# A vision layer without a setup block: weights split where they are first needed, and three reorderings inside the attention step

## The edit

The setup block is gone. Its loads, centring and splits move into phase A: the embedding matrix and image 0 are loaded first, and the query/key/value and projection matrices are centred and split by DVE at the end of step 0. The mixture weights are loaded in step 2 and split in 13 pieces (9 of w1 and w3, 3 of w2, 1 of the gate), one a step, from step 6 on ACT and step 7 on DVE. Inside the step, PE does the row transposes of the normed hidden rows ahead of the second half of the first query/key transposes; ACT does both last exponents ahead of the oT copy; DVE forms the output's remainder before the mean of the hidden rows.

```diff
-            weights = [(qkv_f, qkv_hi, qkv_lo, w_qkv), (lin_f, lin_hi, lin_lo, w_lin),
-                       (proj_f, proj_hi, proj_lo, w_proj), (gate_f, gate_hi, gate_lo, w_gate),
-                       (w13_f, w13_hi, w13_lo, w13), (w2_f, w2_hi, w2_lo, w2)]
-            tailed = [qkv_f, proj_f, gate_f]
-            others = [(id32, ident), (biascls, bias_cls), (gbias, gate_bias), (bef4, before4), (bef8, before8)]
-
+            weights = [(lin_f, w_lin), (qkv_f, w_qkv), (proj_f, w_proj), (w13_f, w13), (w2_f, w2), (gate_f, w_gate)]
+            consts_a = [(id32, ident), (biascls, bias_cls)]
+            consts_b = [(gbias, gate_bias), (bef4, before4), (bef8, before8)]
...
-            with nc.Block() as block:
-                @block.sync
-                def _(sp):
-                    for n, (f, _, _, dram) in enumerate(weights):
-                        sp.dma_start(f[:], dram).then_inc(w_loaded[n], 16)
-                    for tile, dram in others:
-                        sp.dma_start(tile[:], dram).then_inc(consts_loaded, 16)
-                    sp.wait_ge(consts_loaded, 16 * len(others))
-
-                @block.scalar
...
-                @block.vector
-                def _(dve):
-                    dve.wait_ge(w_loaded[0], 16)
-                    for k in range(2):
-                        qk = qkv_f[:, k, 0:2 * C].rearrange("p (h d) -> p h d", d=D)
-                        dve.tensor_reduce(qk_mean[:, k, :], qk, AX.X, ALU.add).then_inc(w_centred, 1)
-                    dve.wait_ge(w_centred, 2)
-                    dve.tensor_scalar(qk_mean[:], qk_mean[:], 1.0 / D, None, ALU.mult).then_inc(w_lo_done, 1)
-                    dve.wait_ge(w_lo_done, 1)
-                    for k in range(2):
-                        qk = qkv_f[:, k, 0:2 * C].rearrange("p (h d) -> p h d", d=D)
-                        mean = qk_mean[:, k, :].unsqueeze(2).broadcast_to([128, 2 * HEADS, D])
-                        last = dve.tensor_tensor(qk, qk, mean, ALU.subtract)
-                    last.then_inc(w_centred, 1)
-                    for n, (f, hi, lo, _) in enumerate(weights):
-                        dve.wait_ge(w_hi_done, n + 1)
...
+            def load_weight(n):
+                tile, dram = weights[n]
+                sp.dma_start(tile[:], dram).then_inc(w_loaded[n], 16)
+
             def step(k):
+                if k.c == 2:
+                    for n in (W_13, W_2, W_GATE):
+                        load_weight(n)
+                    for tile, dram in consts_b:
+                        sp.dma_start(tile[:], dram).then_inc(consts_b_loaded, 16)
                 if k.back(5).active():
                     store(k.back(5))
                 if k.back(-3).active():
                     load(k.back(-3))
 
-            for n in range(3):
-                load(Index(0, n))
+            load_weight(W_LIN)
+            load(Index(0, 0))
+            load_weight(W_QKV)
+            for tile, dram in consts_a:
+                sp.dma_start(tile[:], dram).then_inc(consts_a_loaded, 16)
+            load(Index(0, 1))
+            load_weight(W_PROJ)
+            load(Index(0, 2))
             run(step)
+            sp.wait_ge(consts_b_loaded, 16 * len(consts_b))
...
                 if part == 0:
                     pe.wait_ge(xlo_done, n.times(2, 2))
+                    if n.c == 0:
+                        pe.wait_ge(lin_split, 1)
...
                 if n4.active():
                     attend(n4, 1)
+                if n2.active():
+                    if n2.c == 0:
+                        pe.wait_ge(consts_a_loaded, 16 * len(consts_a))
+                    pe.wait_ge(xnorm_done, n2.times(1, 1))
+                    if reached(n2.times(2)):
+                        pe.wait_ge(qknorm_done, n2.times(2))
+                    transpose_tokens(x_feat, xnorm, xT_done)
                 if n3.active():
                     if n5.active():
                         pe.wait_ge(onorm_done, n5.times(2, 2))
                     transpose_qk(n3, 0, 1)
-                if n2.active():
-                    pe.wait_ge(xnorm_done, n2.times(1, 1))
-                    if reached(n2.times(2)):
-                        pe.wait_ge(qknorm_done, n2.times(2))
-                    transpose_tokens(x_feat, xnorm, xT_done)
                 if n1.active():
                     embed(n1, 1)
...
+            def attention_weights():
+                act.wait_ge(w_loaded[W_LIN], 16)
+                act.activation(lin_hi[:], lin_f[:], ACT.Copy, scale=SW).then_inc(lin_hi_done, 1)
+                act.wait_ge(w_centred, 4)
+                act.activation(qkv_hi[:], qkv_f[:], ACT.Copy, scale=SW).then_inc(qkv_hi_done, 1)
+                act.wait_ge(w_loaded[W_PROJ], 16)
+                act.activation(proj_hi[:], proj_f[:], ACT.Copy, scale=SW).then_inc(proj_hi_done, 1)
+
+            def mixture_piece(i):
+                if i < NE:
+                    if i == 0:
+                        act.wait_ge(w_loaded[W_13], 16)
+                    hi, f = w13_hi[:, :, i], w13_f[:, :, i]
+                elif i < NE + NE // 3:
+                    if i == NE:
+                        act.wait_ge(w_loaded[W_2], 16)
+                    three = slice(3 * (i - NE), 3 * (i - NE) + 3)
+                    hi, f = w2_hi[:, three], w2_f[:, three]
+                else:
+                    act.wait_ge(w_loaded[W_GATE], 16)
+                    hi, f = gate_hi[:], gate_f[:]
+                act.activation(hi, f, ACT.Copy, scale=SW).then_inc(piece_hi_done, 1)
...
                 if n4.active():
                     exponent(n4, 2, 0)
+                    exponent(n4, 2, 1)
                     oT_copy(n4, 1)
-                    exponent(n4, 2, 1)
                 if n2.active():
                     xT_out(n2)
...
                 if n2.active():
                     qT_copy(n2, 0)
-
+                if 0 <= k.c - FIRST_PIECE < PIECES:
+                    mixture_piece(k.c - FIRST_PIECE)
+
+            attention_weights()
+            act.wait_ge(consts_set, 1)
             run(step)
...
+            def remainder(lo, hi, f):
+                return dve.scalar_tensor_tensor(out=lo, in0=f, scalar=SW, in1=hi, op0=ALU.mult, op1=ALU.subtract)
+
+            def tailed_split(hi, lo, f, done):
+
+                remainder(lo[:, 0], hi[:, 0], f[:, 0])
+                dve.tensor_copy(lo[0:64, 1], hi[0:64, 1])
+                dve.memset(lo[64:128, 1], 0.0)
+                remainder(hi[64:128, 1], hi[64:128, 1], f[64:128, 1]).then_inc(done, 1)
+
+            def attention_weights():
+                dve.wait_ge(w_loaded[W_QKV], 16)
+                for k in range(2):
+                    qk = qkv_f[:, k, 0:2 * C].rearrange("p (h d) -> p h d", d=D)
+                    dve.tensor_reduce(qk_mean[:, k, :], qk, AX.X, ALU.add).then_inc(w_centred, 1)
+                dve.wait_ge(w_centred, 2)
+                dve.tensor_scalar(qk_mean[:], qk_mean[:], 1.0 / D, None, ALU.mult).then_inc(w_centred, 1)
+                dve.wait_ge(w_centred, 3)
+                for k in range(2):
+                    qk = qkv_f[:, k, 0:2 * C].rearrange("p (h d) -> p h d", d=D)
+                    mean = qk_mean[:, k, :].unsqueeze(2).broadcast_to([128, 2 * HEADS, D])
+                    last = dve.tensor_tensor(qk, qk, mean, ALU.subtract)
+                last.then_inc(w_centred, 1)
+                dve.wait_ge(qkv_hi_done, 1)
+                tailed_split(qkv_hi, qkv_lo, qkv_f, qkv_split)
+                dve.wait_ge(proj_hi_done, 1)
+                tailed_split(proj_hi, proj_lo, proj_f, proj_split)
+
+            def mixture_piece(i):
+                dve.wait_ge(piece_hi_done, i + 1)
+                if i < NE:
+                    hi, lo, f = w13_hi[:, :, i], w13_lo[:, :, i], w13_f[:, :, i]
+                    remainder(lo[:, 0], hi[:, 0], f[:, 0])
+                    dve.tensor_copy(lo[0:64, 1, 0, :], hi[0:64, 1, 0, :])
+                    dve.tensor_copy(lo[64:128, 1, 1, :], hi[64:128, 1, 1, :]).then_inc(piece_copied, 1)
+                    dve.wait_ge(piece_copied, i + 1)
+                    remainder(hi[64:128, 1], hi[64:128, 1], f[64:128, 1]).then_inc(pieces_split, 1)
+                elif i < NE + NE // 3:
+                    three = slice(3 * (i - NE), 3 * (i - NE) + 3)
+                    remainder(w2_lo[:, three], w2_hi[:, three], w2_f[:, three]).then_inc(pieces_split, 1)
+                else:
+                    tailed_split(gate_hi, gate_lo, gate_f, pieces_split)
...
                 for t in range(2):
                     dve.bn_stats(stats[:, t, :], h[q][:, t, :]).then_inc(stats_done, 1)
+
+            def hidden_mean(n):
                 dve.wait_ge(stats_done, n.times(2, 2))
                 settle(dve, settled)
...
                 if n5.active():
                     o_out(n5, 1)
+                if 0 <= k.c - FIRST_PIECE - 1 < PIECES:
+                    mixture_piece(k.c - FIRST_PIECE - 1)
                 if n3.active():
...
                 if n5.active():
 ```

(45 more changed lines are left out.)

## The program it belongs to

```python
h = concat([cls_token, patchify(x) @ W_lin.T + b_lin])       # 64 images x 197 tokens x 192
# attention, 12 heads of 16
q, k, v = split(layernorm(h) @ qkv_weight.T)
q = head_norm(q) * D ** -0.5; k = head_norm(k)
h = h + (softmax(q @ k.T) @ v) @ proj_weight.T
# mixture of 8 experts and a shared one, on layernorm(h)
w, idx = gate(y, gate_weight, gate_bias)                      # 2 groups of 4, then 2 experts
h = h + sum_e cw[:, e] * ((silu(y @ w1[e].T) * (y @ w3[e].T)) @ w2[e].T) \
      + (silu(y @ sw1.T) * (y @ sw3.T)) @ sw2.T
```

## The kernel as it stood

| | |
|---|---|
| median of 3 runs | 1811.99 us |
| profiled execution, own time | 1810.96 us |
| its span | 1809.2 us |
| busy: PE, DVE, ACT, POOL | 1704.5 (94%), 1297.7 (72%), 978.8 (54%), 336.6 us (19%) |
| PE busy in 0 to 35 us | 0.11 us |
| PE busy in 320 to 520 us (phase A) | 194.54 us |
| DVE and ACT busy in 320 to 520 us | 133.57 and 120.54 us |
| PE busy in 1100 to 1300 us (phase B) | 200.00 us |
| setup: DVE centring, two reductions, scale, two subtractions | 1.01, 0.19, 1.03 us |
| setup: ACT qkv_hi, lin_hi; DVE lin_lo | 1.16, 1.15; 1.36 us |
| setup: DVE first qkv_lo, w13 remainders (two) | 0.76; 2.56 and 2.56 us |
| TensorE's first instruction at | 34.88 us |
| DVE forms h of image 0 at | 40.88 us |
| one steady step: PE's row transposes; ACT's xT_hi at | 609.83 us; 610.60 us |

### One profiled run, no edit

How to read it: one execution, slowest core, us unless ns; L and a number is a source line. 1 busy time by engine, 2 the same in 40 slices (tenths; PEclk the granted TensorE clock), 3 DMA queues, 4 the chain that set the end, 5 groups by cost and what they waited for, 6 DMA issues and landing times. The chain is left out here.

```text
span 1809.2 us, 45442 instructions
## 1 busy us (share of the span) xinstructions
PE 1704.5 (94%) x17682; PEld 1172.8 (65%) x17682; DVE 1297.7 (72%) x3626; ACT 978.8 (54%) x2079; POOL 336.6 (19%) x402
## 2 busy tenths in 40 slices
PE   1899999999999999999999859999999999999998
PEld 1677777777777777777777535555565555555555
DVE  4566666666666666666666448888888888888887
ACT  2466656656655655566666534545545454545453
POOL 1000000000000000000000014343434444343433
PEclk9999999999999999999999969999999999999999
DMA  6232333322223332233330010101010000001000
GB/s 203 62 72 72 73 72 73 72 66 68 69 71 73 72 70 69 72 72 73 72 72 19 15 39 19 36 18 36 19 37 27 28 28 27 28 27 35 17 18 16
DMA packets 40866, 95.26 MB, mean 53 GB/s; under 512 B 4491, under 2 KB 17454, under 8 KB 40526
## 3 DMA queue, kind: packets, MB, share of 16 engines
q1 hardware_dynamic: 31438, 72.89, 12.9%
q0 software_dynamic: 9216, 19.47, 7.0%
HBM read 92.44 MB, written 19.37 MB: 62 GB/s over the span
## 5 line engine op out<-in xcount | busy, mean ns | idle before, releaser
L598 ACT ACTIVATE prob<-ps_sc 99x792 f32<-99x792 f32 x384 | 317.3, 827 | 56.4 <-PE ps_sc L440 56.4
L1259 POOL TENSOR_TENSOR in_lo<-inner,in_hi 128x512 f16<-128x512 f32 (+1 forms) x225 | 257.6, 1145 | 433.6 <-ACT act L1046 433.2
L1192 DVE SCALAR_TENSOR_TENSOR acc<-ps_y,comb,acc 128x192 f32<-128x192 f32 (+1 forms) x700 | 242.0, 408 | 0.3 <-PE ps_y L988 0.3
L1054 ACT ACTIVATE in_hi<-inner 128x512 f16<-128x512 f32 (+1 forms) x225 | 140.3, 623 | 181.3 <-DVE inner L1174 181.3
L1046 ACT ACTIVATE act<-ps_h 128x512 f32<-128x512 f32 (+1 forms) x225 | 131.7, 585 | 189.7 <-PE ps_h L972 189.7
L1174 DVE SCALAR_TENSOR_TENSOR inner<-ps_h,act 128x512 f32<-128x512 f32 (+1 forms) x225 | 153.8, 683 | 103.3 <-ACT act L1046 99.6
L383 PE MATMUL ps_hid<-lin_hi,x_hi 128*99 128x192 f16 x768 | 191.0, 249 | 39.0 <-DVE x_lo L661 34.9
L986 PE MATMUL ps_y<-w_hi,in_hi 128*128 128x192 f16 (+1 forms) x900 | 223.9, 249 | 4.0 <-DVE acc L1192 2.6
L987 PE MATMUL ps_y<-w_lo,in_hi 128*128 128x192 f16 (+1 forms) x900 | 221.4, 246 | 0.0
L988 PE MATMUL ps_y<-w_hi,in_lo 128*128 128x192 f16 (+1 forms) x900 | 221.4, 246 | 0.0
L807 POOL DMA_DIRECT2D x_hi<-xp x64 | 34.0, 532 | 915.4 <-PE ps_hid L385 893.7
(11 more groups left out here) (156 smaller groups left out, 3658.6 us busy)
## 6 DMA issues: line engine op xcount, KB each, us to landing
xin<-xp SPq DMA_DIRECT2D x64, 594.0 KB, 4.4
x_hi<-xp POOLq DMA_DIRECT2D x64, 297.0 KB, 4.0
hidden_dram<-h SPq DMA_DIRECT2D x64, 147.0 KB
hin<-hidden_dram SPq DMA_DIRECT2D x24, 384.0 KB, 3.0
out<-acc SPq DMA_DIRECT2D x24, 384.0 KB, 2.3
w_f<-w SPq DMA_DIRECT2D x1, 2304.0 KB, 9.9
hidden_dram<-h SPq DMA_DIRECT2D x64, 0.8 KB
w_f<-w SPq DMA_DIRECT2D x1, 864.0 KB, 11.9
```

Source lines behind the costliest of these rows:

```text
L598: act.activation(prob[quad][:, places].rearrange("p h m s -> p h (m s)"), ps_sc[0:TR, places, 0:2 * SLOTS], ACT.Exp, scale=D ** -0.5 / (SQ ...
L1192: last = dve.scalar_tensor_tensor(out=acc[p][0:R, t, :], in0=ps_y[half_no][0:R, u * C:(u + 1) * C], scalar=comb[p][0:R, t, e:e + 1], in1=b ...
L1259: pool.tensor_tensor(in_lo[b][:, 0:N], inner[b][:, 0:N], in_hi[b][:, 0:N], ALU.subtract).then_inc(inlo_done, 1)
```

## A guess before measuring

Until 34.88 us TensorE waits while DVE works through the weights; then TensorE bounds the attention half at about 15.35 us a step. 1812 - 18 (start) - 14 - 5 (waits) = 1775 us, range 1762 to 1789.

## Measured

Faster: a run takes 2.7% less time than it did.

The kernel after takes 1763.64 us (median of 4 executions, 1759.49 to 1764.90), the kernel before 1812.47 us (median of 4): a ratio of 0.973, 95% interval 0.971 to 0.975, or 48.8 us less. The forecast was 1775 us, 37 us less, in a range of 1762 to 1789. The profiled execution took 1764.90 us with a span of 1763.0 us.

What follows compares the result with a forecast made beforehand.

Steps and rivals of the forecast that it cites:

- The start: Before the first product: with the setup barrier gone, first matmul about 22 us sooner, h of image 0 18 us net.
- The wait ahead of the first query product: TensorE's steady-step wait for xT_lo: xT_lo ends about 0.25 us sooner, the 0.22 us wait goes, 14 us.
- The wait ahead of the projection: TensorE's 0.18 us wait for onT_lo ends, up to 12 us; residual about 0.2 us later, so 5 us counted.
- The 13 pieces: Mixture weight splits: under 1 us of DVE each, in idle time ahead of the kT and oT copies.
- The other side, 1818 us: Reordered DVE queue limits, kT copy and residual each holding TensorE 0.4 us a step; loads contend; slower, chance 0.03.

## Looking back

### Why the prediction was right in sign and range, and too small by 12 us

The main cause of the gain is the order of the step, and the start is the smaller part: the three reorderings alone, with the setup block kept, took the kernel from 1811.9 to 1778.0 us, 34 us of the 48.8. They take two waits of TensorE, of 0.38 and 0.34 us, out of each of 64 steps, give 0.21 us back at a third place, and shorten the step from 15.38 to 14.82 us. The removal of the setup block is worth 13 to 14 us: 12.6 us by itself (1809.7 to 1797.1), and 1778.0 less 1763.6 = 14.3 us on top of the reorderings.

- **The start: the first matmul about 22 us sooner, h of image 0 at about 23 us, 18 us net.** The marks came near the forecast: VectorE's first x_lo at 9.05 us (10 to 13 forecast), TensorE's first product 24.3 us sooner (34.89 to 10.57), h of image 0 at 22.46 us, 18.4 us sooner. What stands before that product is image 0 and the embedding matrix, which the forecast called the projection matrix. The term was nevertheless too large, since the filling of the pipeline behind it was slower: from h of image 0 to h of image 4 the kernel after took 53.7 us, the kernel before 50.7. TensorE sat idle for 7.43 us while VectorE split the attention weights, and the granted clock stood at 0.50 (its lower level of 1.2 GHz) from 20 to 30 us. The Trainium skill, "TensorE: Matmul & The Clock Gate", Part 1, says that the array is throttled by default and that activity releases it; the clock of 0.50 after the idle 7.43 us agrees. With the setup removal alone TensorE was idle there for 6.98 us, but the clock was full from 30 us on, the filling took 50.9 us and the execution 1792.6 us, where others of that kernel took 1798.8 and 1798.9 us. In the kernel after the clock was 0.82 in 30 to 35 us, 0.86 and 0.80 in the next two stretches of 5 us, and 0.72 in 50 to 55 us. The 3 us more go with these low stretches after 30 us; why they come in some executions stays open. The order of the step is not shown to be their cause: from 18.2 to 19.0 us, before any reordered instruction, the clock was already 0.50 in the kernel after and 1.00 with the setup removal alone.
- **The wait ahead of the first query product: 14 us from the idle column's 0.22 us a step.** The mechanism was right, the size was not. It was 0.38 us a step: the distance between starts fell from 0.64 to 0.26 us, some 24 us over 64 steps. The step that failed is the reading of the idle column (the idle time that the profile gives before an instruction) as the whole wait; that column starts at the drawn end of the transposes, which are drawn 0.42 us long where the next product can start after 0.25 us. The forecast had xT_lo end 0.25 us sooner; it ended 0.38 us sooner. With ScalarE's order alone put back (the oT copy between the two last exponents) the full 0.38 us returned and the kernel took 1785.5 us. With TensorE's order alone put back (the row transposes behind the query/key transposes) 0.15 us returned and it took 1769.7 us. So the exponent ahead of the oT copy is what carries it, and the earlier row transposes only help once it is out of the way.
- **The wait ahead of the projection: up to 12 us, 5 counted, since the residual comes later.** Both directions were right. The wait was 0.34 us and not 0.18 (the same reading), and the later residual gave back 0.21 us, near the 0.2 us of the forecast. Net 0.13 to 0.17 us a step, 8 to 11 us; with VectorE's order alone put back (the mean of the hidden rows ahead of the output's remainder) the kernel took 1771.5 us, 7.8 us more.
- **The 13 pieces in which the mixture weights are split lie in idle time.** Nearly: while they run, nine steps of the kernel after take 14.94 us in place of 14.82, 1.1 us in all. With the setup removal alone, so with the old orders of the step, they cost nothing: its steps were 15.38 us there too.
- **The other side, 1818 us, did not come.** In it the reordered queue of VectorE holds TensorE for 0.4 us a step, with the kT copy and with the residual, and contended loads give back most of the start. The residual holds it for 0.21 us, and no wait for the kT copy shows between 120 and 900 us. The price of 1818 us fits 0.4 us a step in all (26 us, and 17 us of the start lost). Held 0.4 us at each of the two places, as the forecast says, the kernel would have lost 51 us and come to about 1843 us.

In sum, 18 + 14 + 5 = 37 us was forecast, and 18.4 - 2.9 + 32.4 - 1.0 - 0.7 = 46.2 us came between the profiled spans. (The medians lie 48.8 us apart: the profiled execution of the kernel after was the slowest of its four, and that of the kernel before lay 1.5 us under its median.) The start was 2.5 us too high (15.5 for 18), the two waits 13 us too low (32.4 for 19). That the total stayed in the range is owed in part to misses of opposite sign.

### What to carry to other kernels

Size a short repeated wait on TensorE from start to start, against a place in the trace where what follows the same instructions waits for nothing, and not from the idle column: here 0.22 us stood for 0.38 us and 0.18 us for 0.34 us, in each of 64 steps. In an in-order queue, put an operation that is already ready into the idle time ahead of one that must wait (the exponent ahead of the oT copy: 22 us), and follow what it pushes back on the same engine. Work moved out of a setup block into a filling pipeline can still leave a gap there. Here it was 7.43 us, TensorE worked at a granted clock of 0.50 behind it, and of the 18.4 us by which the first image came sooner 12.6 to 14.3 us were left between the medians.

### What the runs showed that was not expected

The filling of the pipeline differs between executions of one kernel: with the setup removal alone they lay between 1792.6 us (mean granted clock 0.989) and 1798.9 us (0.985), where the kernel before beside it, with a clock of 0.991 to 0.992, stayed within 1809.1 to 1811.5 us. The kernel after lay between 1759.5 us (0.989) and 1765.7 us (0.985) in eight executions. From h of image 0 to h of image 4 it took 53.7 us in both of its profiles, and 50.0 to 50.9 us in those of the four kernels that share its start and have one order or all three put back. No run here shows what decides it.
